# A graph network on one core: three-pass gates, projections by node half during the gates, and attention weighed with the values as weights

### What is the reference?

```python
# layer 1, after the edge messages m
agg = jax.ops.segment_sum(m, dst, num_segments=h.shape[0])
gi = agg @ W_ih.T + b_ih
gh = h @ W_hh.T + b_hh
r = jax.nn.sigmoid(i_r + h_r)
z = jax.nn.sigmoid(i_z + h_z)
n = jnp.tanh(i_n + r * h_n)
h_new = (1.0 - z) * n + z * h
# ... batch norm, residual, then x = layernorm(...)

# layer 2: softmax over the edges that leave each node, per head
q, k, v = jnp.split(x @ W, [512, 1024], axis=-1)
aw = jnp.einsum('ehf,ehf->eh', q[src] * scaling, k[dest])
e = jnp.exp(aw - segment_max(aw, src)[src])
alpha = e / segment_sum(e, src)[src]
out = segment_sum(alpha[:, :, None] * v[dest], src)
x = layernorm(x + out)
```

### What does the change do?

- Gates: block 0 stays as it was. From block 1 on all products are done in three passes; ScalarE and VectorE split the remaining weight parts during block 0, GpSimd splits the block's aggregate (`m_hi`, `m_lo`) beside the hidden state. The gates' scratch tiles have one buffer in place of two.
- Between gates and projections: no barrier. Blocks 0 to 4 are turned between the gate products of blocks 6 and 7, and the projections go by halves of the nodes: the eight groups of the first half, then those of the second, through four banks in place of two. The low parts of the key and value weights are made by GpSimd in place of VectorE.
- The counts are loaded after the fourth group of queries is stored, not ahead of the gates; the node sums (`outdeg`) are taken during the value groups.
- Attention: probabilities are written over the logits, in three buffers. Four units are weighed together: the values of the head are the weights (64 columns) and 256 probabilities are streamed, once into the upper and once into the lower half of the result's partitions. The result comes out turned, is copied by ScalarE, turned back by TensorE and scaled by VectorE for four units at a time.
- The split of `wn` is moved ahead of the barrier behind the attention. Some semaphores of the first stage are merged.

```diff
+        late_h = ((2, 2), (3, 2), (3, 0), (3, 1), (2, 1))
+        late_i = tuple((k, c) for k in (2, 3, 0, 1) for c in range(3))
...
-        rz_s = rows(120, 2, 2 * D)
-        n_s = rows(128, 2, D)
-        d_s = rows(132, 2, D)
+        rz_s, n_s, d_s = at(128, 4), at(132, 2), at(134, 2)
...
-        logit = rows(64, 2, N)
-        prob = rows(164, 2, N)
-        prob_t = rows(180, 2, N)
+        logit = [at(kb, 4) for kb in (64, 164, 168)]
+        prob_t = [[rows(kb, KD, 4 * P) for kb in kbs] for kbs in ((48, 56), (180, 68))]
+        att_t = rows(188, 2, 2 * P)
...
         def group(g):
-            return g // (2 * KD), g % (2 * KD) // 2, g % 2
+            return g % (2 * KD) // KD, g % KD, g // (2 * KD)
...
# GpSimd
+                if i:
+                    n = half_done(pool.tensor_copy(m_hi[i % 2][:], m_t[:, :, s]))
+                    pool.wait_ge(pool_half, n)
+                    pool.tensor_tensor(m_lo[:, :, s], m_t[:, :, s], m_hi[i % 2][:].bitcast(F32), ALU.subtract).then_inc(hx_split, 1)
-            pool.wait_ge(gate_mm, NB)
+            pool.wait_ge(gate_mm, NB - 1)
             pool.wait_ge(s_wq, 16)
             split(wq_s, wq_hi, wq_lo)
+            for n, (whole, hi, lo) in enumerate(((wk_s, wk_hi, wk_lo), (wv_s, wv_hi, wv_lo))):
+                for k in range(KD):
+                    pool.wait_ge(wk_half, n * KD + k + 1)
+                    pool.tensor_tensor(lo[:, k, :], whole[:, k, :], hi[k][:].bitcast(F32), ALU.subtract).then_inc(wk_split, 1)
...
# TensorE, gates
-                    if (k, c) in parts:
-                        three_passes(pe, bank, k, hx_hi[i % 2][:, k, :], hx_lo[i % 2][:, k, :], whh_hi[k, c][:], whh_lo[k, c][:],
-                                     start=start, stop=stop)
+                    if i or (k, c) in parts:
+                        mm = three_passes(pe, bank, k, hx_hi[i % 2][:, k, :], hx_lo[i % 2][:, k, :], whh_hi[k, c][:], whh_lo[k, c][:],
+                                          start=start, stop=stop)
...
+                if i == NB - 2:
+                    pe.wait_ge(gate_free, NB - 2)
+                    for n in range(4):
+                        pe.wait_ge(x_set, NB + n + 1)
+                        turn_block(2 * NB + n, xn, 4 + n)
+                if i == NB - 1:
+                    pe.wait_ge(gate_free, NB - 1)
+                    pe.wait_ge(x_set, NB + 5)
+                    turn_block(2 * NB + 4, xn, 3)
...
+                for n, (k, c) in enumerate(late_i):
+                    if i == 0:
...
+                    else:
+                        if i == 1:
+                            pe.wait_ge(whh_split_late, len(parts) - EARLY + len(late_h) + n + 1)
+                        mm = three_passes(pe, ps[:, q + c, :], k, m_hi[i % 2][:, k, :], m_lo[:, k, s], wih_hi[k, c][:],
+                                          wih_lo[k, c][:], start=(k == 2 and c == 2), stop=(k == 1))
...
# TensorE, projections
-            pe.wait_ge(gate_free, NB - 1)
-            for i in range(NB):
-                if i == 4:
-                    end_phase(pe, 4)
-                pe.wait_ge(x_set, NB + i + 1)
-                if i >= 4:
-                    pe.wait_ge(x2_out, i - 3)
-                turn_block(2 * NB + i, xn, i % 4)
             for g in range(4 * KD + NB):
+                if g == 1:
+                    pe.wait_ge(gate_free, NB)
+                    for n in (5, 6):
+                        pe.wait_ge(x_set, NB + n + 1)
+                        turn_block(2 * NB + n, xn, n - 1)
+                if g == 6:
+                    pe.wait_ge(x_set, 2 * NB)
+                    turn_block(2 * NB + 7, xn, 6)
...
+                if KD <= g < 5 * KD:
+                    pe.wait_ge(qk_lo, g - KD + 1)
+                bank = ps[:, g % 4, :]
...
+                for n, (weights, moved) in enumerate(order):
+                    if g == KD and n >= 2 * KD:
+                        pe.wait_ge(wk_split, n - 2 * KD + 1)
...
+                    mm = pe.matmul(bank, weights, moved, start=(n == 0), stop=(n == 3 * KD - 1))
...
# TensorE, attention
-            def weigh(u):
-                h, i = u // NB, u % NB
-                if i == 0 and h >= 2:
-                    pe.wait_ge(s_att, h - 1)
-                for b in range(NB):
-                    if b % 4 == 0:
-                        pe.wait_ge(s_tout, 2 * u + 1 + b // 4)
-                    mm = pe.matmul(ps[:, 6 + h % 2, i * DH:(i + 1) * DH], prob_t[:, u % 2, b * P:(b + 1) * P],
-                                   v_s[:, b, h * DH:(h + 1) * DH], start=(b == 0), stop=(b == NB - 1))
-                mm.then_inc(s_pv, 1)
+            def weigh(n, c):
+                h = n // 2
+                if c == 0 and n >= 2:
+                    pe.wait_ge(s_att, n - 1)
+                pe.wait_ge(s_tout, 8 * n + 7 + c)
+                for b in range(4):
+                    for a in range(2):
+                        mm = pe.matmul(ps[a * DH:(a + 1) * DH, 6 + n % 2, 0:2 * P], v_s[:, 4 * c + b, h * DH:(h + 1) * DH],
+                                       prob_t[n % 2][c][:, b, a * 2 * P:(a + 1) * 2 * P], start=(c == 0 and b == 0),
+                                       stop=(c == 1 and b == 3))
+                if c == 1:
+                    mm.then_inc(s_pv, 1)
+
+            def turn_back(n):
+                pe.wait_ge(att_out, n + 1)
+                for g in range(2):
+                    mm = pe.transpose(ps[:, 6 + n % 2, (2 + g) * P:(3 + g) * P], att_t[:, n % 2, g * P:(g + 1) * P], ident[:])
+                mm.then_inc(att_mm, 1)
             U = H * NB
-            for u in range(U + 3):
-                if u < U:
-                    scores(u)
+            scores(0)
+            for u in range(U + 8):
+                if u + 1 < U:
+                    scores(u + 1)
                 if 2 <= u < U + 2:
                     turn_probs(u - 2)
-                if u >= 3:
-                    weigh(u - 3)
+                if u >= 11 and u % 4 == 3:
+                    turn_back((u - 11) // 4)
+                if 6 <= u < U + 6 and u % 4 == 2:
+                    weigh((u - 6) // 4, 0)
+                if u >= 8 and u % 4 == 0:
+                    weigh((u - 8) // 4, 1)
```

More of the change, by code:

```diff
@@ L142, in gnn_kernel @@
         EARLY = 4
-        whh_hi = {kc: fast(f"whh_hi_{n}", kb, [P, D]) for n, (kc, kb) in enumerate(zip(parts, (56, 58, 68, 70, 48, 50, 136)))}
-        whh_lo = {(k, c): fast(f"whh_lo_{k}_{c}", 138 + 6 * k + 2 * c, [P, D]) for k, c in parts}
+        late_h = ((2, 2), (3, 2), (3, 0), (3, 1), (2, 1))
+        late_i = tuple((k, c) for k in (2, 3, 0, 1) for c in range(3))
+        whh_hi = {kc: fast(f"whh_hi_{n}", kb, [P, D]) for n, (kc, kb) in
+                  enumerate(zip(parts + late_h, (56, 58, 68, 70, 48, 50, 136, 0, 2, 4, 6, 8)))}
+        whh_lo = {(k, c): fast(f"whh_lo_{k}_{c}", 138 + 6 * k + 2 * c, [P, D]) for k, c in parts + late_h}
+        wih_hi = {kc: fast(f"wih_hi_{n}", kb, [P, D]) for n, (kc, kb) in enumerate(zip(late_i, (*range(10, 32, 2), 120)))}
+        wih_lo = {(k, c): fast(f"wih_lo_{k}_{c}", (174 if k < 2 else 108) + 6 * (k % 2) + 2 * c, [P, D]) for k, c in late_i}
         hx_hi, hx_lo = ([fast(f"hx_{n}_{u}", kb, [P, KD, P]) for u, kb in enumerate(kbs)] for n, kbs in
@@ L150, in gnn_kernel @@
         agg_hi, agg_lo = fast("agg_hi", 120, [P, KD, N]), fast("agg_lo", 174, [P, KD, N])
-        m_t = rows(92, KD, N)
+        m_t, m_lo = rows(92, KD, N), fast("m_lo", 92, [P, KD, N])
+        m_hi = [fast(f"m_hi_{u}", 122 + 2 * u, [P, KD, P]) for u in range(2)]
         indeg_all = at(162, 4)
-        rz_s = rows(120, 2, 2 * D)
-        n_s = rows(128, 2, D)
-        d_s = rows(132, 2, D)
+        rz_s, n_s, d_s = at(128, 4), at(132, 2), at(134, 2)
         x2_hi = fast("x2_hi", 76, [P, KD, N])
[L158 to L163, removed]
+        x2_lo = fast("x2_lo", 92, [P, KD, N])
+        stage = [fast(f"stage_{n}", kb, [P, 2, 512]) for n, kb in enumerate((48, 56, 68, 156))]
+        q_h = [fast(f"q_h{n}", kb, [P, N]) for n, kb in enumerate((116, 92))]
+        k_h = [fast(f"k_h{n}", kb, [P, 2, N]) for n, kb in enumerate((108, 96))]
         v_s = rows(124, NB, D)
@@ L424, in _ @@
                              .rearrange("a p n -> p a n"), stage[g % 4][:, :, :].bitcast(F32)).then_inc(s_qk[g % 4], 16)
+                if g == 3:
+                    sp.wait_ge(s_cnt, 16)
+                    sp.dma_start(cnt, cnt_dram).then_inc(s_cback, 16)
             for h in range(H):
-                for g in range(2 * KD + h // 2 * 2, 2 * KD + h // 2 * 2 + 2):
-                    sp.wait_ge(s_qk[g % 4], 16 * (g // 4 + 1))
+                sp.wait_ge(s_qk[h // 2], 64)
                 if h == 1:
@@ L439, in _ @@
                 if h == 1:
+                    for u in range(4):
+                        sp.wait_ge(s_qk[u], 64)
                     sp.dma_start(wn_s, wn.rearrange("(k p) n -> p k n", p=P)).then_inc(s_wcn, 16)
```

(223 more changed lines are left out.)

105 lines of the change are left out of this document (46 added, 59 removed).

### What did one profiled run look like?

One profiled execution on the slowest core, in us unless ns is written; L12 is line 12 of the kernel. 1 busy time (PEld: TensorE's weight loads), 2 busy tenths in 40 slices (PEclk: granted clock), 3 DMA queues, 4 the chain that ended last, 5 costly groups with the idle time before them and its releaser, 6 DMA issues.

```text
span 1157.8 us, 18292 instructions
## 1 busy us (share of the span) xinstructions
PE 1032.8 (89%) x5067; PEld 785.5 (68%) x5068; DVE 768.0 (66%) x1408; ACT 602.8 (52%) x931; POOL 364.5 (31%) x375
## 2 busy tenths in 40 slices
PE   6575994799999999997999999599899999996997
PEld 2233772577777777775855555378699999996786
DVE  5684952699898988986534454653376666666665
ACT  2345530799898889885111222262355555554330
POOL 1332103577777777773220100200030000003060
PEclk9676897899999999998899999899999999998899
DMA  7002416888888888883620000236522222202101
GB/s 254 1 1 83 183 74 224 255 259 261 259 261 261 257 262 262 259 263 113 269 91 1 1 1 0 73 127 201 145 56 55 56 56 56 55 1 107 40 19 55
DMA packets 62582, 152.18 MB, mean 131 GB/s; under 512 B 8240, under 2 KB 25392, under 8 KB 62256
## 3 DMA queue, kind: packets, MB, share of 16 engines
q1 hardware_dynamic: 41392, 82.08, 22.0%
q0 software_dynamic: 21120, 69.22, 19.1%
HBM read 130.30 MB, written 20.97 MB: 131 GB/s over the span
## 4 chain that ended last, share of the span: by engine, by line
PE 62%; POOL 15%; DVE 9%; issue 8%; ACT 2%; DMA 2%; SPq 1%; DVEq 0%; ACTq 0%
POOL arena L512 15%; PE ps L1031 9%; PE ps L963 7%; PE ps L324 5%; PE ps L326 5%; PE ps L325 5%; PE ps L1010 5%; PE ps L1019 5%; PE ps L884 4%; PE ps L785 3%; PE ps L957 3%; PE ps L899 3%; DVE arena L1225 3%; DMA arena<-in_attr_t_dram 1%; PE ps L1083 1%
## 5 line engine op out<-in xcount | busy, mean ns | idle before, releaser
L512 POOL DMA_INDIRECT arena<-messages_dram,src_i x264 | 253.6, 961 | 147.6 <-issue 137.3
L1351 DVE SCALAR_TENSOR_TENSOR msg_lo<-ps,msg_hi 128x1024 fp32r<-128x1024 f32 x132 | 161.5, 1224 | 9.2 <-ACT msg_hi L670 2.8
L661 ACT ACTIVATE ps<-arena 128x1024 f32<-128x1024 f32 x132 | 135.7, 1028 | 29.2 <-DMA arena<-messages_dram,src_i 17.0
L670 ACT ACTIVATE msg_hi<-ps 128x1024 fp32r<-128x1024 f32 x132 | 133.8, 1013 | 2.5 <-PE ps L884 2.4
L884 PE MATMUL ps<-w1e_hi,attr_hi 128*128 128x512 f32 x264 | 108.7, 412 | 29.0 <-ACT ps L661 27.5
L1453 DVE CUSTOM_DVE_ANT_0 arena<-ps,arena 128x1024 f32<-128x1024 f32 x64 | 78.3, 1225 | 82.8 <-PE ps L1010 82.6
L1031 PE MATMUL ps<-arena 128*128 128x64 f32 x1024 | 121.3, 272 | 0.0
L730 ACT ACTIVATE arena<-arena,low 128x1024 f32<-128x1024 f32 x64 | 73.4, 1149 | 91.3 <-DVE low L1453 91.3
L1031 PEld LDWEIGHTS ps<-arena 128*128 128x128 f32 x1024 | 119.3, 192 | 0.0
L899 PE MATMUL ps<-msg_hi,oh_edge 128*128 128x512 f32 x264 | 104.7, 397 | 2.9 <-DVE msg_lo L1351 2.4
L884 PE MATMUL ps<-w1e_hi,attr_lo 128*128 128x512 f32 x264 | 103.9, 394 | 0.0
(11 more groups left out here) (280 smaller groups left out, 1941.4 us busy)
## 6 DMA issues: line engine op xcount, KB each, us to landing
arena<-in_attr_t_dram SPq DMA_DIRECT2D x132, 128.0 KB, 4.0
queries_keys_dram<-stage SPq DMA_DIRECT2D x16, 512.0 KB, 2.8
k_h<-queries_keys_dram SPq DMA_DIRECT2D x16, 512.0 KB, 6.9
arena<-messages_dram,src_i POOLq DMA_INDIRECT x264, 4.1
counts_dram<-arena SPq DMA_DIRECT2D x1, 4096.0 KB, 13.1
turned_counts_dram<-arena SPq DMA_DIRECT2D x8, 512.0 KB, 2.6
arena<-counts_dram SPq DMA_DIRECT2D x1, 4096.0 KB, 15.6
q_h<-queries_keys_dram SPq DMA_DIRECT2D x16, 256.0 KB, 5.1
```

The lines of the kernel that those rows point to most:

```text
L512: pool.indirect_dma_start(out=gath[:, u, j * D:(j + 1) * D], out_offset=None, in_=p_dram, in_offset=bass.IndirectOffsetOnAxis(ap=src_i[:, ...
L661: act.activation(pair(u), gath[:, u % SLOTS, :], ACT.Copy).then_inc(seeded, 1)
L670: act.activation(msg_hi[:, u % PAIRS, :], pair(u), ACT.Relu).then_inc(hi_set, 1)
L1351: dve.scalar_tensor_tensor(msg_lo[:, u % PAIRS, :], pair(u), 0.0, msg_hi[:, u % PAIRS, :].bitcast(F32), ALU.max, ALU.subtract).then_inc(lo ...
```

### How long did it take before?

| what | value |
|---|---|
| time, median of 3 runs | 1162.23 us (1159.97 to 1162.64) |
| the profiled execution: its own time, its span | 1159.86 us, 1157.8 us |
| TensorE products, weight loads: busy share of the span | 89%, 68% |
| VectorE, ScalarE, GpSimd: busy share | 66%, 52%, 31% |
| chain that ended last, by engine | TensorE 62%, GpSimd 15%, VectorE 9%, issue 8% |

### What was predicted before the run?

The prediction took TensorE to bound the kernel where the change acts. Gains of 17 us in the gates, 12 between gates and projections and 36 in the attention sum to 65 us, so 1097 us, range 1076 to 1138.

### Faster or slower?

Faster: a run takes 7.1% less time than it did.

The changed kernel takes 1079.89 us, median of 4 runs (1078.88 to 1081.01), against 1161.99 us for the kernel before (4 runs): a ratio of 0.9293, 95% interval 0.9276 to 0.9310, 82 us less. The profiled execution has a span of 1078.7 us (1157.8 before).

The account below looks back on a forecast made before the run.

Parts of the forecast that it names:

- the case without that: Attention weighing: if the two column halves do not overlap, only some 27 us are left, 1135 us.
- I expect 2.95 us: Attention: time of one unit with overlap, against 3.58 us before; 64 x 0.63 = 40 us gained.
- less 4 us for the longer drain: Attention: 4 us taken off the 40 us gain for a longer drain, leaving 36 us.
- the 2.8 us that the prediction gave TensorE: Attention: TensorE's need per unit if the column halves overlap, beside 2.67 us for VectorE.
- The saving of a product: Gates from block 1: three passes save 0.15 us per product, 17 products a block, 2.6 us a block.
- 1 us was taken off the sum: Gates: 18 us over seven blocks was computed, but 17 us was counted.
- one row of 0.24 us: Gates: one fp32r pass takes 0.24 us, three some 0.71, against 859 ns for a raw product.
- waits for wk and for VectorE's tail remain: Between gates and projections: these waits stay, so 12 us gained of 26 us with only 11 us of TensorE work.
- the prediction's way to slower: Attention: no overlap, 1 us of TensorE per 64-wide/whole-array switch, 32 switches, new waits: 1170 us; slower chance 0.05.

### Why was the prediction right, and where its terms fell short?

The forecast was 1097 us (1076 to 1138) from three terms: 17 us in the gates, 12 between gates and attention, 36 in the attention. Measured were 1079.89 us, with 19, 17 and 44.5 us in these stretches. The mechanisms of the gates and of the attention were right, and between them two waits that the forecast kept did not come. All three terms were too small, together by 16 us.

**The main cause is the weighing (the products of the probabilities with the values) by 64-column weights on both halves of the array.** The prediction hung most of the attention's gain on the two halves running side by side, and priced the case without that at 1135 us. With both products of each pair put on the same half, and nothing else changed, the kernel took 1136.8 us: 16 records (TensorE instructions) took 3.60 us in place of 1.88, and the attention 54.6 us more. So some 55 of the 79 us by which the profiled spans differ hang on the overlap, which the kernel before could not show. The Trainium skill, "TensorEngine Tiling (Array Packing)", Key Properties, says that different tiles execute loads and products in parallel, and its section Theoretical Speedup gives up to 2x for a dimension of at most 64; these runs agree, with 1.91. That the price of 1135 us was nearly met is partly luck: without overlap it had the attention lose 2 us, and it lost 10 (247.1 us against 237.0), while the other two stretches gain 7.5 us more than forecast.

**The step that missed in the attention** was "I expect 2.95 us" for a unit "less 4 us for the longer drain". A unit took 2.89 (842.96 to 854.53 us, four units, 11.57 us), TensorE being busy throughout. That is more than the 2.8 us that the prediction gave TensorE, as 16 records take 1.88 us and not 1.72 and the scores behind a weighing 1.12; but the 0.15 us that it added on top, for which it named no wait, did not show. Nor did the 4 us for the drain: the stretch is 192.5 us, and 64 units of 2.893 make 185.2, which leaves 7.4 us for start and drain; before it was 237.0 with 64 of 3.585, which leaves 7.6.

**In the gates** the saving of a product was put at 0.15 us, and 1 us was taken off the sum without a term that says for what. With the gates of blocks 1 to 7 put back to raw products the kernel took 22.4 us more and its gates 21.5, 0.18 us for each of the 119 products. The pass was read too dear: one row of 0.24 us stood for all, while 72 passes of a block took 16.3 us ((134.6 - 18.0 of block 0, 585.88 to 603.86, - 2.2 of the turns) / 7), 0.227 us each. The splits cost nothing, as TensorE was busy for 134.00 of 134 us. The stretch shows 19.3 us since 2.2 us of turns (transposes) were moved into it.

**Between gates and attention** the step that failed was "waits for wk and for VectorE's tail remain". Next to none did: from the last gate product to the end of the projections TensorE was busy for 70.90 of 85.86 us before and for 67.21 of 67.65 us after. Its idle time went from 15.0 to 0.4 us, and of the 3.7 us less work 2.2 are the turns moved into the gates. With the projections held until the last block was normalised, and turns, banks and order left as changed, the kernel took 14.2 us more. VectorE's tail has not gone: in that run 12.0 us pass from the last gate product to the turn that waits for it, 15.3 in the kernel before. The products of the first groups are run under it. That four banks let TensorE run ahead of the copies and stores fits this, but no run went back to two.

**The three parts account for the whole.** In the profiled executions raw gate products lengthen the gates by 21.5 us, held-back projections the stretch behind them by 12.9 and weighing on one half the attention by 54.6, together 89.0. Without its overlap the new attention is 10.1 us slower than the old one, which leaves 78.9 against the measured 79.1. What no run took apart nearly cancels: 2.2 us of turns moved into the gates and 1.8 us more ahead of them, against 4.3 us more saved between gates and attention. The parts were taken away one at a time and need not add exactly.

### What carries over to other kernels?

Where TensorE bounds a stage and a product has only 64 result columns, put the narrow operand in as weights and let neighbouring products go to different halves of the result's partitions; here the form without that overlap cost 10 us more than the old one, so check it by putting both on one half, not by reordering. A long DMA in the chain of waits is a cost only if the bounding engine stands idle under it: look at its busy time in that window first. A tail of one engine behind a stage is closed by splitting the next stage so that its first part needs nothing of the tail, as long as the splitting work fits beside the bounding engine.

### What did the runs show of the hardware that was not expected?

- TensorE starts a product for the free half before earlier products of the other half have ended: with four products for partitions 0 to 63 and then four for 64 to 127, the second series of records began 0.9 us after the first, while three records of the first had yet to start, and the 16 records took 2.79 us, where 3.60 is a strict sequence and 1.88 strict pairs. The trace does not name the half of a record; this is read from two series of eight starts, each 0.22 us apart.
- The scores that follow a weighing take 1.12 to 1.14 us, those that follow a turn of the probabilities 0.93 (before: 0.98 after a weighing on the whole array). It is the same in the runs with both products on one half and with the halves in turn, so the overlap is not what makes it: 0.2 us each time, where the prediction's way to slower took 1 us for a switch. In the changed kernel and in both of these runs the first weight load of the scores starts 0.27 us before the records ahead of it end when these are a turn, and 0.07 us when they are a weighing (before: 0.22), which is the 0.2 us. The Trainium skill, "TensorEngine Tiling (Array Packing)", Key Properties, says that a change of the tiling mode drains TensorE. The later weight load and the 0.2 us would agree with that, but no run took the change away.
